# Storing the last eight tiles of a macaron layer's result in two pieces, from two engines

## What was changed

The store of a round becomes a helper that takes the engine that issues, a range of tiles and a list of sequences. Rounds 0 to 2 are stored as before. The last round is stored in two pieces of four tiles, transfers of 64 KB: tiles 24 to 27 by SP, eight transfers, and tiles 28 to 31 by SP for the even sequences and by ACT for the odd ones, four transfers each. Both engines wait for the same counts of sums, and at the end SP waits for all 40 transfers.

```diff
--- before.py
+++ after.py
@@ -501,6 +501,14 @@
 
             return v if width == ITEM else v.rearrange("p (c t) -> p c t", t=ITEM)[:, :, 0:width]
 
+        def store_result(eng, n0, n1, batches):
+
+            eng.wait_ge(y_sh, n1 // 2)
+            eng.wait_ge(added, 2 * n1)
+            for b in batches:
+                eng.dma_start(out[b, n0 * STEPS:n1 * STEPS].rearrange("(n t) d -> t n d", t=STEPS),
+                              g.x[b * STEPS:(b + 1) * STEPS, n0:n1]).then_inc(stored, 16)
+
         block = ctx.enter_context(nc.Block())
 
         @block.tensor
@@ -880,6 +888,8 @@
                 if first:
                     for t in range(tiles_per_item * (m - 1), tiles_per_item * m):
                         scale_first(t)
+            if final:
+                store_result(act, TILES - 4, TILES, range(1, BATCH, 2))
             if first:
                 act.wait_ge(t_done, SHARED + SPARSE)
                 act.wait_ge(y_out[0], scatters[0])
@@ -1242,15 +1252,6 @@
                     sp.dma_start(g.w_dram[:, bass.ds(q * bit, bit)],
                                  g.wf[:, bass.ds(q * bit + KEPT * WEXP, bit)]).then_inc(w_saved, 16)
 
-            def store_result(r):
-
-                sp.wait_ge(y_sh, SHARED // 4 * (r + 1))
-                sp.wait_ge(added, 2 * ROUND * (r + 1))
-                for b in range(BATCH):
-                    t0 = r * ROUND * STEPS
-                    sp.dma_start(out[b, t0:t0 + ROUND * STEPS].rearrange("(n t) d -> t n d", t=STEPS),
-                                 g.x[b * STEPS:(b + 1) * STEPS, r * ROUND:(r + 1) * ROUND]).then_inc(stored, 16)
-
             sp.wait_ge(y_out[0], scatters[0])
             sp.wait_ge(y_out[1], scatters[1])
             results = g.outs[0:2 * BATCH * TIME].rearrange("(k t p) d -> p t k d", k=2, p=P)
@@ -1259,10 +1260,11 @@
                     sp.wait_ge(added, 2 * (t - FETCHES) + 2)
                 sp.dma_start(gat[t % FETCHES].rearrange("p (k d) -> p k d", k=2), results[:, t]).then_inc(gat_in[t % FETCHES], 16)
                 if final and t % ROUND == FETCHES - 1 and t >= ROUND:
-                    store_result(t // ROUND - 1)
+                    store_result(sp, t // ROUND * ROUND - ROUND, t // ROUND * ROUND, range(BATCH))
             if final:
-                store_result(TILES // ROUND - 1)
-                sp.wait_ge(stored, 16 * BATCH * (TILES // ROUND))
+                store_result(sp, TILES - ROUND, TILES - 4, range(BATCH))
+                store_result(sp, TILES - 4, TILES, range(0, BATCH, 2))
+                sp.wait_ge(stored, 16 * BATCH * (TILES // ROUND + 1))
 
 
 
```

## The computation

```python
def ffn(x):                       # 8 experts, the best 2 of them, and a shared one
    shared = (silu(xf @ sw1) * (xf @ sw3)) @ sw2
    rw, sel = top_k(xf @ router_w.T + experts_bias, 2)
    cw = one_hot(sel) weighted by softmax(rw)
    moe = sum over e of cw[:, e] * ((silu(xf @ w1[e]) * (xf @ w3[e])) @ w2[e])
    return moe + shared
x = L0_attn_x                     # (8, 512, 256) float32
x = x + 0.5 * ffn(layernorm(x))
x = x + attention(layernorm(x))   # rmsnorm, softmax gates, a scan over the 512 steps
x = x + 0.5 * ffn(layernorm(x))
return x
```

## Where the time went without the edit

| | before |
|---|---|
| time, median of 3 runs | 1832.88 us (1830.75 to 1833.24) |
| profiled execution, its time | 1833.91 us |
| profiled execution, its span | 1832.2 us |
| PE busy | 1572.6 us (86%) |
| DVE busy | 1251.9 us (68%) |
| ACT busy | 848.7 us (46%) |
| mean DMA traffic | 147 GB/s |
| the 32 stores to `out` | 128 KB each, 3.0 us from issue to landing |

### Its profile

How to read it: one execution, slowest core, us unless ns; L and a number is a source line. 1 busy time by engine, 2 the same in 40 slices (tenths; PEclk the granted TensorE clock), 3 DMA queues, 4 the chain that set the end, 5 groups by cost and what they waited for, 6 DMA issues and landing times. The chain is left out here.

```text
span 1832.2 us, 42786 instructions
## 1 busy us (share of the span) xinstructions
PE 1572.6 (86%) x14180; PEld 1223.0 (67%) x14181; DVE 1251.9 (68%) x4483; ACT 848.7 (46%) x1624; POOL 906.3 (49%) x1260
## 2 busy tenths in 40 slices
PE   2778799999994789999989999988268899999996
PEld 2667698988882445555555555555257799998895
DVE  6887433333359489999999999999968533333356
ACT  3666544444445444444444444444454344444442
POOL 1215444444335567777777777777310244444310
PEclk9988899999995899999999999999569999999998
DMA  9600222223237399999999999999425112122136
GB/s 186 240 1 30 70 94 101 94 86 107 89 96 213 88 228 237 242 238 235 233 227 234 242 241 236 234 234 226 122 82 224 30 61 66 60 63 62 54 116 175
DMA packets 207176, 270.15 MB, mean 147 GB/s; under 512 B 78448, under 2 KB 185456, under 8 KB 202672
## 3 DMA queue, kind: packets, MB, share of 16 engines
q1 hardware_dynamic: 191744, 226.00, 46.8%
q0 software_dynamic: 15280, 42.24, 7.5%
HBM read 147.86 MB, written 120.32 MB: 146 GB/s over the span
## 5 line engine op out<-in xcount | busy, mean ns | idle before, releaser
L592 PE MATMUL psum<-work,expert_weights 128*128 128x256 f16 (+1 forms) x5280 | 593.5, 270 | 28.1 <-DVE work L1072 16.5
L592 PEld LDWEIGHTS psum<-work,expert_weights 128*128 (+1 forms) x5280 | 497.0, 99 | 92.8 <-issue 20.2
L1422 PE MATMUL psum<-gate_weights,work 128*128 128x272 f16 (+1 forms) x3840 | 481.7, 270 | 7.0 <-POOL work L1705 3.7
L1422 PEld LDWEIGHTS psum<-gate_weights,work 128*128 128x128 f16 x3840 | 314.8, 98 | 120.6 <-issue 62.8
L1072 DVE SCALAR_TENSOR_TENSOR work<-work,psum 128x512 f32<-128x512 f32 (+1 forms) x220 | 143.5, 652 | 325.0 <-ACT work L814 324.4
L1182 POOL DMA_INDIRECT work<-token_rows,tokens_of_slots x142 | 140.5, 989 | 359.9 <-PE psum L513 250.9
L1777 DVE TENSOR_REDUCE work<-psum 128x8 bf16<-128x136 f32 x1024 | 294.9, 291 | 26.0 <-PE psum L1422 26.0
L607 PE MATMUL psum<-expert_weights,work 128*128 (+1 forms) x2472 | 306.0, 273 | 4.0 <-DVE work L1079 2.3
L1079 DVE TENSOR_TENSOR work<-work 128x512 f16<-128x512 f32 (+1 forms) x220 | 158.6, 721 | 163.4 <-ACT work L821 163.4
L814 ACT ACTIVATE work<-psum 128x512 f32<-128x512 f32 (+1 forms) x220 | 124.8, 567 | 313.5 <-PE psum L592 307.9
L607 PEld LDWEIGHTS psum<-expert_weights,work 128*128 128x128 f16 x2472 | 235.2, 98 | 32.5 <-issue 5.5
(11 more groups left out here) (197 smaller groups left out, 1521.7 us busy)
## 6 DMA issues: line engine op xcount, KB each, us to landing
gates<-expert_weights SPq DMA_DIRECT2D x128, 576.0 KB, 6.5
expert_weights<-gates SPq DMA_DIRECT2D x128, 576.0 KB, 7.1
work<-expert_outputs SPq DMA_DIRECT2D x64, 256.0 KB, 3.4
expert_weights<-in_w SPq DMA_DIRECT2D x18, 512.0 KB, 10.7
split_weights<-expert_weights SPq DMA_DIRECT2D x18, 512.0 KB, 2.7
expert_weights<-split_weights SPq DMA_DIRECT2D x1, 9216.0 KB, 36.9
token_rows<-gate_weights SPq DMA_DIRECT2D x2, 4096.0 KB, 14.6
expert_weights<-in_W_a POOLq DMA_DIRECT2D x17, 256.0 KB, 4.3
```

What stands on the lines that cost most here:

```text
L592: last = pe.matmul(ps[:, h, c * ITEM:c * ITEM + width], g.wf[:, bass.ds(wbase + off, P)], xt[par][:, lx, k, 0:width], start=(i == 0), stop ...
L1422: last = pe.matmul(out, left[:, l, k], right[r][:, k], start=(i == 0), stop=(i == 5))
```

## Forecast, written ahead of the run

The prediction took storing the last eight tiles after the last combine as the bound. Halving 4.89 us of issuing saves 2.45 us, taken as 2.5: from 1832.88 to 1830.4 us, range 1828.9 to 1831.9.

## On the chip

Change in run time: -0.21%.

| | before | with the change |
|---|---|---|
| time, median of 20 runs each | 1833.06 us (1830.19 to 1835.91) | 1829.79 us (1825.82 to 1833.23) |
| ratio | | 0.9979, 95% interval 0.9973 to 0.9985 |
| profiled span | 1832.2 us | 1828.1 us |
| last combine ends (start of the last DVE row + 1.92) | 1824.51 us | 1823.78 us |
| from there to the end of the span, called "the tail" below | 7.7 us | 4.3 us |

The change saves 3.3 us: 0.18% by the two medians, 0.21% by the ratio of the runs. Of the 4.1 us between the two spans, 3.4 lie in the tail. The other 0.7 us lie ahead of it; the single runs of one kernel spread over 6 to 7 us, so a difference of that size between two profiles can't be put down to the change.

What follows compares the result with a forecast made beforehand.

Steps and rivals of the forecast that it cites:

- The end is set by storing the last tiles, and nothing else is on that path.: After DVE's last combine: nothing computes any more, storing the last eight tiles sets the end, 2.7 us after the last issue.
- The first piece (tiles 24 to 27, eight transfers from SP) starts as soon as SP has issued its last fetch, and is out of the way before the last combine.: On SP from 1819.43 us: eight issues take 4.8 us, ending at 1824.25, or 5.81 us, ending 0.7 us late.
- The feared slower end: First piece at 1.502 us an issue holds SP until 1831.4; the end comes at 1837.2 us; chance of slower 0.05.
- The fetches ahead of the first piece keep their times.: On SP's queue: fetches are issued ahead of tiles 24 to 27's stores and should keep their times; no size given.
- The last piece is 4 x 0.61 = 2.45 us in place of 4.89, so 2.45 us are saved.: After the last combine: four issues on SP beside four on ACT save 2.45 us, or 1.75 if SP comes late.
- The gain was expected to stay within 0.2%: Whole kernel: a gain of 2.5 us, 0.14%; the chance of staying within 0.2% was 0.78.
- a gain beyond that bound: Whole kernel: over 0.2% (3.7 us) faster, needing issues near the shortest, 0.338 us; chance 0.17.
- By bytes alone 512 KB less would be 3.5 us less.: In the tail: at 147 GB/s, 735 KB in 5 us, 512 KB less saves 3.5 us if only bytes counted.
- Issuing is the limit, or else bytes are.: In the tail: savings reckoned by issues, 2.45 us, or by bytes, 3.5 us; the prediction called them much the same.

## Looking back

### Why the prediction was right in its mechanism and short in its size

The main cause: the stores behind the last combine (DVE's last addition) are the end of the program, and the change left half of their bytes and about a third of their issuing time there (1.4 us to the start of the last issue in place of 4.5). The time from the last combine to the end of the program, the tail, fell from 7.7 to 4.3 us in the traces, 3.4 us, and the measured time by 3.3 us (1833.06 to 1829.79, ratio 0.9979, 0.9973 to 0.9985).

How the 3.4 us divide was measured on kernels that make only a part of the change, each from one profile; two profiles of the change itself gave 4.3 and 4.4 us:

| stores behind the last combine | issued by | last combine to end |
|---|---|---|
| 8 x 128 KB (before) | SP | 7.7 us |
| 8 x 128 KB | SP and ACT | 7.1 us |
| 16 x 64 KB | SP and ACT | 6.5 us |
| 8 x 64 KB, the other 8 issued earlier | SP | 5.8 us |
| 8 x 64 KB, the other 8 issued earlier (the change) | SP and ACT | 4.3 us |

- *The end is set by storing the last tiles, and nothing else is on that path.* Right. From the last combine on no engine computes in either trace, and what the tail lost is what the time lost, 3.4 and 3.3 us.
- *The first piece (tiles 24 to 27, eight transfers from SP) starts as soon as SP has issued its last fetch, and is out of the way before the last combine.* Right, and faster than forecast: its eight issues were to take 4.8 us, perhaps 5.8; they took 0.43 us each, the longest 0.484, and the last of them started at 1822.0 us, 1.8 us ahead of the last combine. The feared slower end, with issues of 1.5 us that hold SP back, did not come.
- *The fetches ahead of the first piece keep their times.* Not shown either way. The fetch that the last combines wait for took 4.14 us before, and 4.45 and 3.49 us in two profiles of the change.
- *The last piece is 4 x 0.61 = 2.45 us in place of 4.89, so 2.45 us are saved.* This is the term that was mis-sized. The 0.61 us was an average over eight 128 KB issues of which the first two take 0.34 and 0.43 us and later ones up to 0.83. A 64 KB issue took 0.43 to 0.44 us at the median on either engine. The last issue now starts 1.4 us after the last combine in place of 4.5, 3.1 us saved; the end comes 2.9 us after it in place of 3.2, another 0.3 us saved, which the sum took as unchanged. (The prediction set the 2.7 us from the end of the last issue to the end of the program beside landings of 2.6 to 4.4 us, which count from the start of an issue: the last store landed 2.7 us after 1829.0 us, and 0.5 us more passed to the end.) So 3.4 where 2.45 was reckoned and 2.5 forecast, and 1829.79 us instead of 1830.4, inside the range. The gain was expected to stay within 0.2%; it is 0.18% by the medians and 0.21% by the ratio, whose interval, 0.15 to 0.27%, lies on both sides of that bound. The prediction held a gain beyond that bound possible only with issues near 0.338 us; the bound was reached with issues of 0.43.
- *By bytes alone 512 KB less would be 3.5 us less.* The prediction called this much the same as its 2.45 us, though it is 1 us more, and the figure is close to the measured one by chance. It divided all bytes by an average of 147 GB/s that includes the stretch without traffic ahead of the first packet. With the number of queues and the size of the transfers kept, taking 512 KB out of the tail was worth 6.5 - 4.3 = 2.2 us, and 2.0 of them are issuing: the last issue started 3.4 us after the last combine with all sixteen transfers there, and 1.4 us with eight. The rest, 1.2 us, is the second queue and the halved transfers.
- *Issuing is the limit, or else bytes are.* With 64 KB transfers it was issuing. With eight of them on SP alone the traffic was held to 125 GB/s by the issues, and giving ACT half of them saved 1.4 us. With eight 128 KB transfers the second queue saved 0.6 us of tail, and no time that could be told from noise (ratio 0.9998, 0.9986 to 1.0009): the last two issues on each queue took 1.24 to 1.41 us, and transfers landed up to 4.6 us after their issue. That bytes waiting held them up fits this but isn't shown.

Done by themselves, the early piece (tiles 24 to 27, stored ahead of the last combine) with SP alone saves 1.9 us, ACT's half of eight 128 KB transfers 0.6, and the whole change 3.4. The 0.9 us between can't be put down to the two helping each other, as the size of the transfers differs too: with sixteen 64 KB transfers behind the last combine the two engines save 1.2 us. Sixteen 64 KB transfers from SP alone were not run. An estimate can be made from SP's eight 64 KB issues behind the last combine, which started 0.46 us apart, the last of them 2.5 us ahead of the end: fifteen such steps are 6.9 us, and the tail would be 9.4 us. Halving by itself would then lengthen it.

The Trainium skill says on its page "DMA: Bandwidth & Descriptors", under "Issuing engines are not separate DMA queues", that transfers started from several engines run on the same 16 DMA engines and that only the sequencer's time to start them is saved, usually little beside the transfer. The first half fits the 0.6 us that ACT saved with eight 128 KB transfers in the tail. The saving was not little at the end of this program: giving ACT half of the issues took 1.4 us off the 5.8 us of tail that eight 64 KB transfers took from SP alone.

What stays open: why 128 KB issues are held from the third on and 64 KB issues are not, with the same bytes to be stored; and whether the early piece delays the last fetches. The two steps of 0.6 us in the table rest on one profile each.

### What to carry to other kernels

When the program ends with stores, only what is issued after the last computation counts: send off early whatever is ready, and price the rest as the time to the last issue's start plus the time from there to the end of the program, here 1.4 + 2.9 us. Take the price of an issue from transfers of the size that you will issue, first ones apart from queued ones, and not from the average of a row. A second issuing engine pays where the issues themselves are the limit (1.4 us with eight 64 KB transfers), and less where the issues get longer by it (0.6 us with eight of 128 KB).

### What the runs showed of the hardware that was not expected

- An issue is not a fixed price. With four 128 KB stores on each of two queues the first two took 0.34 to 0.44 us and the next two 1.24 to 1.41 us. With eight 64 KB stores on each, the same 1 MB, none took over 0.51 us.
- The same 1 MB to the same place took 7.1 us in eight transfers and 6.5 us in sixteen of half the size, from the same two engines: the smaller ones landed 2.7 us after their issue at the latest, the larger ones 4.6 us.
- In the stretch with traffic, SP alone, issuing eight 64 KB stores one after another, drew 125 GB/s; SP and ACT together drew 194 GB/s with eight and 214 GB/s with sixteen.
